# A graph attention kernel: another order of TensorE's work in the messages of the first two attention phases

### What is the reference?

```python
def _gat(x, src, dst, W, a_src, a_dst, b, concat):
    h = (x @ W).reshape(n, h_, c_)
    e = (h * a_src).sum(-1)[src] + (h * a_dst).sum(-1)[dst]
    e = jnp.where(e > 0, e, 0.2 * e)
    w = jnp.exp(e - jax.ops.segment_max(e, dst, num_segments=n)[dst])
    alpha = w / (jax.ops.segment_sum(w, dst, num_segments=n)[dst] + 1e-16)
    return jax.ops.segment_sum(h[src] * alpha[:, :, None], dst, num_segments=n) + b   # as (n, h_ * c_)

# each node also has an edge to itself
h = jax.nn.elu(_gat(x, src, dst, W1, as1, ad1, b1, True) + x @ s1W + s1b)
h = jax.nn.elu(_gat(h, src, dst, W2, as2, ad2, b2, True) + h @ s2W + s2b)
```

### What does the change do?

In the list of TensorE's stages of the first two attention phases, `product` moves from behind `N.product` of half 0 (and behind `A.turn`, the `late` part) to the front, and `turn` goes ahead of `A.product` (the `early` part). The offsets, and so the unit that each stage handles at a place, stay; so do the lists of all other engines and the third phase.

```diff
                     early, late = A.tensor(pe, FIRST, GROUPS - FIRST, 0, BESIDE)
-                    weave(pe, [*early, (turn, 0, 1, 0, U, 0), (lambda i, k: N.product(pe, i, k, 0), 5, 1, 0, U, 0), *late,
-                               (product, 1, 1, 0, U, 0), (lambda i, k: N.product(pe, i, k, 1), 5, 1, 0, U, 0), (n_turn, 4, 1, 0, U, 0)],
+                    weave(pe, [(product, 1, 1, 0, U, 0), (turn, 0, 1, 0, U, 0), *early, (lambda i, k: N.product(pe, i, k, 0), 5, 1, 0, U, 0),
+                               *late, (lambda i, k: N.product(pe, i, k, 1), 5, 1, 0, U, 0), (n_turn, 4, 1, 0, U, 0)],
                           tail=[(U + 3, extra), (U + 6, lambda: n_turn(XI, XK)), (U + 7, lambda: N.product(pe, XI, XK, 0)),
                                 (U + 7, lambda: N.product(pe, XI, XK, 1))])
```

### Where does the old version spend its time?

How to read it: one execution, slowest core, us unless ns; L and a number is a source line. 1 busy time by engine, 2 the same in 40 slices (tenths; PEclk the granted TensorE clock), 3 DMA queues, 4 the chain that set the end, 5 groups by cost and what they waited for, 6 DMA issues and landing times. The chain is left out here.

```text
span 6242.5 us, 88335 instructions
## 1 busy us (share of the span) xinstructions
PE 4197.0 (67%) x20840; PEld 3078.8 (49%) x20840; DVE 3998.3 (64%) x13563; ACT 3486.6 (56%) x8858; POOL 3942.8 (63%) x4450
## 2 busy tenths in 40 slices
PE   1333339997436666799979699976488860188885
PEld 0111125554225555577768588856477750044443
DVE  4444446666758898666644577754588860387776
ACT  0111114445868888788856355546466650088887
POOL 2777767773666676355547466657266657577776
PEclk8555559998557777899989899987699985599998
DMA  5222226544966777699979699976499970144443
GB/s 212 63 63 63 63 64 129 129 132 140 290 203 206 224 221 224 225 330 335 341 267 328 214 357 357 359 236 195 143 322 335 337 240 5 25 135 131 132 131 97
DMA packets 796519, 1248.42 MB, mean 200 GB/s; under 512 B 257432, under 2 KB 401572, under 8 KB 794344
## 3 DMA queue, kind: packets, MB, share of 16 engines
q1 hardware_dynamic: 669832, 1027.99, 49.6%
q0 software_dynamic: 126176, 214.79, 13.2%
HBM read 581.00 MB, written 669.13 MB: 200 GB/s over the span
## 5 line engine op out<-in xcount | busy, mean ns | idle before, releaser
L442 POOL DMA_INDIRECT g_got<-rows,srcb x588 | 579.3, 985 | 520.4 <-DVE g_diff L2135 375.6
L442 POOL DMA_INDIRECT g_seen<-sd,srcb x588 | 567.3, 965 | 250.2 <-issue 192.9
L442 POOL DMA_INDIRECT g_got<-rows,hidx x588 | 601.6, 1023 | 179.2 <-issue 179.2
L2306 PE MATMUL g_pY<-g3w,g_dT 128*128 128x512 f32 (+1 forms) x1568 | 559.2, 512 | 2.6 <-ACT g_heads L2365 2.3
L442 POOL DMA_INDIRECT l_got<-x,edge_idx x393 | 373.3, 950 | 205.1 <-DVE l_bu L1368 99.8
L442 POOL DMA_INDIRECT e_xs<-in_x,e_slot x392 | 386.1, 985 | 119.5 <-issue 119.5
L610 PE MATMUL e_psT<-ident,e_acc 128*128 128x128 f32 x196 | 93.2, 475 | 524.1 <-DVE e_acc L563 524.1
L637 ACT ACTIVATE e_attv<-e_logit,batt 128x1 f32<-128x1 f32 x196 | 57.7, 295 | 674.7 <-DVE e_logit L550 674.7
L2306 PEld LDWEIGHTS g_pY<-g3w,g_dT 128*128 128x128 f32 x1568 | 307.2, 201 | 229.2 <-issue 211.9
L1520 PE MATMUL g_bank<-g2d,g_hx 128*128 128x264 f32 x1568 | 406.0, 388 | 0.0
L2365 ACT ACTIVATE g_heads<-g_pY,g_s 128x128 f32<-128x128 f32 x1176 | 321.0, 391 | 109.4 <-PE g_pY L2306 109.2
(11 more groups left out here) (516 smaller groups left out, 14504.0 us busy)
## 6 DMA issues: line engine op xcount, KB each, us to landing
g_pre<-home_pre SPq DMA_DIRECT2D x198, 264.0 KB
rows<-g_h SPq DMA_DIRECT2D x198, 256.0 KB
rows<-l_hh SPq DMA_DIRECT2D x98, 512.0 KB
turned<-l_hhT SPq DMA_DIRECT2D x98, 512.0 KB
g_hx<-turned SPq DMA_DIRECT2D x98, 512.0 KB
rows<-g_hh SPq DMA_DIRECT2D x98, 512.0 KB
turned<-g_hhT SPq DMA_DIRECT2D x98, 512.0 KB, 5.1
accd<-g_acc SPq DMA_DIRECT2D x196, 256.0 KB
```

What stands on the lines that cost most here:

```text
L442: return pool.indirect_dma_start(dst, None, table, bass.IndirectOffsetOnAxis(idx, 0))
L2306: last = pe.matmul(to, dT[:, k % 2, kb, t * P:(t + 1) * P], rhs, start=(kb == 0), stop=(kb == KB - 1))
```

### How fast was the old version?

| what | value |
|---|---|
| time, median of 3 runs (lowest to highest) | 6248.74 us (6246.23 to 6250.42) |
| the profiled execution: its time; its span | 6244.32 us; 6242.5 us |
| messages of the first attention phase | about 3540 to 4130 us of the span |
| messages of the second attention phase | about 4500 to 5100 us |
| busy share over the span: TensorE, VectorE, ScalarE, GpSimd | 67%, 64%, 56%, 63% |
| mean granted TensorE clock | 0.813 of full speed |

### What was predicted before the run?

The prediction took TensorE to bound the first phase and near-full DMA queues (share 1.01) the second. Its sum was 6249 + 18 (bank wait) - 3 (second phase) = 6264 us, range 6238 to 6290.

### Faster or slower?

Run time stayed within half a per cent, up by 0.37%.

| | before | after |
|---|---|---|
| time, median of 6 runs (lowest to highest) | 6249.58 us (6245.59 to 6251.91) | 6273.09 us (6263.52 to 6280.89) |
| ratio, 95% interval | | 1.0037 (1.0026 to 1.0049) |
| the profiled execution: time; span | 6244.32 us; 6242.5 us | 6273.61 us; 6271.8 us |
| first phase, first difference to last weighing | 3547.1 to 4127.4: 580.3 us | 3553.8 to 4154.4: 600.6 us |
| second phase, the same | 4513.2 to 5102.0: 588.8 us | 4541.8 to 5134.2: 592.4 us |

A forecast was written before the change was run, and what follows sets the result against it.

The forecast's parts named there:

- TensorE as the limit, with nothing to win: First phase: TensorE is busy throughout at full clock, so any wait lengthens it equally and a reorder wins no idle time.
- The size of the wait: First phase, between the halves of the rows' product sharing one bank: a wait of about 0.19 us per unit.
- the hand-over from the copy's end to the second half: First phase: after ScalarE's copy ends at 3904.12, the bank passes to TensorE after a delay like the 0.04 us.
- The number of places: First phase: the wait was counted over 98 units.
- the predicted 18 us: First phase: loss from the second half's wait for the shared bank, about 0.19 us per unit over 98 units.
- 3 us gained: Second phase: transposes and product run ahead of the dense rows' input wait, releasing differences for the gathers sooner; 3 us.
- The other side that the prediction named: Second phase held by late transposes, not full DMA queues: about 28 us gained against 18 lost, 6239 us; chance of faster 0.17.
- two banks for these groups: Second phase: the rows' product has two banks, so the shared-bank wait doesn't arise there.

### Why was the prediction right?

**The main cause.** The prediction gave 6264 us, 15 more than before, and 6273.09 were measured, 23.5 more. In the first attention phase the message product (`product`, L2306: the transposed differences times the weight) no longer stands between the two halves of the rows' product (`N.product`, L1627 and L1630), which share one PSUM bank. The second half waits until ScalarE has copied the first half out, and TensorE, the limit of that phase, stands still for 0.28 us at each place (one round of its list of stages): a place of 5.97 us became one of 6.25, and the phase took 600.6 us instead of 580.3. With the message product alone put back the time was 6253.71 us, ratio 1.0001 to the kernel before; with the message product left in front and 0.44 us of other transposes moved into the gap it was 6252.67 us, ratio 1.0; with the transposes of the differences alone put back it stayed slow, 6275.87 us, ratio 1.0034. Both directions are shown: the wait goes without the order being undone, and the loss stays as long as the gap holds too little work.

**TensorE as the limit, with nothing to win.** The prediction said that any wait in TensorE's stream lengthens the first phase by as much. It did: wait and lengthening are both 0.28 us per place.

**The size of the wait.** The prediction took 0.19 us per unit over 98 units, 18 us (its own figures, 3904.12 + 0.04 - 3903.98, give 0.18). The wait was 0.28 us. The mis-sized term is the hand-over from the copy's end to the second half: 0.04 us was taken over from the other direction, from the modelled end of TensorE's work to the copy's start, but from ScalarE back to TensorE it is 0.14 us (in the kernel after the copy ends at 3906.20 and the second half starts at 3906.34). The trace of before had this number: behind its last weighing, where nothing stands between the halves, the copy ends at 4130.69 + 0.38 = 4131.07 and the second half starts at 4131.21. With 0.14 in place of 0.04 the prediction's sum gives 0.28.

The number of places was too high: the rows' product starts at place 5 and the dense rows (`A`) end at place 91, which leaves 87 limited places, 87 x 0.28 = 24.4 us. From the first difference to the start of the last dense rows' product the phase lost 23.4 us (545.3 us before: 3547.1 to 4092.39; 568.7 after: 3553.8 to 4122.51).

From there to the last weighing, in the last units without dense rows, it took 31.9 us instead of 35.0, 3.1 less. The places are no shorter there: an undisturbed one takes 4.25 us after and 4.16 before, for after TensorE waits at each for the rows' bank, where before it waited for the copy of the transposed rows. A row of each, before, then after:

```profile
4112.08 0.29 PE L1627 MATMUL g_bank<-bias_g,onesb 128*128 128x264 bf16 x1 [0.46 <-ACT g_ninT L1621]
```

```profile
4133.62 0.27 PE L1627 MATMUL g_bank<-bias_g,onesb 128*128 128x264 bf16 x1 [0.56 <-ACT g_npre L1637]
```

A part of the 3.1 us is the way of counting: the message product now comes first in its place, so the last weighing, which needs the last message product, comes earlier in the last place. Counted to the last start of the rows' product, the phase went from 602.5 to 624.5 us, 22.0 longer, so 1.4 us of the 23.4 remain as given back. The rows, before, then after:

```profile
L1630 PE MATMUL g_bank<-g2d,g_ninT x792: 383/386/386, 3578.5 to 4149.6; 128*128 128x264 f32 x198
```

```profile
L1630 PE MATMUL g_bank<-g2d,g_ninT x792: 382/386/647, 3585.9 to 4178.3; 128*128 128x264 f32 x198
```

In the kernel before two of the last places took 5.25 and 4.92 us, because their transposes waited 1.50 and 1.18 us for differences, and in the kernel after none did; whether the change has a part in that stays open. With the message product alone in front such waits were there again, and the stretch to the last weighing took 34.0 us.

That the predicted 18 us came so close to the 20.3 of the first phase is partly luck: the wait was taken 0.09 us too short and the places 11 too many, and these errors offset each other in part.

**The second phase.** The prediction counted 3 us gained, since transposes and message product run ahead of the wait for the dense rows' input. That wait did go, from 25.0 to 0.7 us per 400 us, but another took its place: TensorE's transposes, now first, wait 36.5 us for the differences where it was 11.6, and the gathers wait no less for the differences, 63.5 us against 57.6. (All of these over 400 us in the middle of the phase.)

With the change in this phase alone the time was 6257.73 us, ratio 1.0003 (0.9993 to 1.0012): no gain and no loss that these runs can tell from none (the interval is -4 to +8 us, so 3 us gained are not ruled out by it). The phase took 588.8 and 589.4 us in the two traces where the transposes come behind the dense rows, and 590.9 to 596.8 in the four where they come ahead, one execution each; whether these few microseconds are real stays open. What sets the pace of this phase, with a DMA share near 1, was not tried. The other side that the prediction named, a gain of 28 us from gathers released sooner, did not come: their waits for the differences grew from 57.6 to 63.5 us.

**A second bank, or other work between.** The Trainium skill, "Perfetto Trace Analysis", section "Matmuls", says that independent matmul groups should rotate through PSUM banks, so that the copy of one overlaps the matmuls of the next. This case agrees, with a limit: the second phase has two banks for these groups, and its waits (400 us in the middle) show none for them; the first has one bank, and other work between them served as well, with 5.97 us per place in the kernel before and 5.96 with the gap filled (3903.58 to 3909.54 between two second halves), against 6.25 with too little in it. A second bank in the first phase was not tried. By the Trainium skill, "PSUM — Partial Sum Buffer", section "Specifications (TRN2)", a bank holds 512 FP32 values per partition, so two halves of 264 (528 values) do not fit one bank; no run here tried it.

### What carries over to other kernels?

Where two matmul groups share a bank, the work listed between them hides the copy. Measure from the end of the first group's stream to the copy's end plus the hand-over (0.72 us here, from 3905.62, when TensorE took up the next work, to 3906.34), and leave at least that much other work there before moving anything out; a place in the trace of before where the work between is already missing, as in a loop's last rounds, shows the whole wait. On an engine without idle time, a move that shortens no chain has little to win and can open a wait; to move work out of such a gap, move something else in, as with the 0.44 us of transposes here. Removing a wait that is not the limit can just give the engine another one, as with that for the dense rows' input in the second phase.

### What did the runs show of the hardware that was not expected?

The hand-over from ScalarE to TensorE is not the same behind each copy. From the end of the 264-column copy to the next matmul it was 0.14 us, in both kernels; behind the 512-column copy of the transposed rows, in the last units of the kernel before, 0.05 us (4132.85 + 0.59 = 4133.44, the next matmul at 4133.49). What makes the difference was not tried. In the other direction, from TensorE's last matmul to ScalarE's copy, the traces give 0.04 us, but that counts from a modelled end and can't be set beside the two.

```profile
4132.85 0.59 ACT L1621 COPY g_ninT<-g_bank 128x512 f32<-128x512 f32 x1
4133.49 0.29 PE L1627 MATMUL g_bank<-bias_g,onesb 128*128 128x264 bf16 x1 [0.68 <-ACT g_ninT L1621]
```

TensorE's busy share hides more than half of such a wait: it fell from 100 to 98.04% while the engine stood still for 0.28 of 6.25 us, 4.5%. The modelled 0.60 us of the four transposes ahead of the wait (3905.62 to 3906.22 in the kernel after) reach 0.16 us into it. The weight loads' share fell from 83.64 to 79.27%, by 5.2% of itself, and the count of matmuls from 572 to 544, by 4.9%. The Trainium skill, "Perfetto Trace Analysis", section "Identifying the Most-Contended Engine", says that matmul busy time is no good measure of how close TensorE is to its peak, because pipelined instructions look smaller in the trace, and points to the weight loads' share. The trace agrees on the measure, 5.2% against the 4.5% that were lost, but not on the direction: here the matmuls look larger, since their modelled durations overlap.
